# Second scores seven units behind the first, and the work around them one unit later

**Profiler page.** One profiled execution on the slowest core, in us unless ns is written; L12 is line 12 of the kernel. 1 busy time (PEld: TensorE's weight loads), 2 busy tenths in 40 slices (PEclk: granted clock), 3 DMA queues, 4 the chain that ended last, 5 costly groups with the idle time before them and its releaser, 6 DMA issues. The chain is left out here.

```text
span 1023.2 us, 18935 instructions
## 1 busy us (share of the span) xinstructions
PE 878.9 (86%) x6400; PEld 628.8 (61%) x6400; DVE 758.5 (74%) x1143; ACT 419.2 (41%) x862; POOL 395.7 (39%) x391
## 2 busy tenths in 40 slices
PE   1687888888888888794599999999989999999996
PEld 0566776776777777663366666666647666666652
DVE  6455777777777777661589999999935797777775
ACT  2224555555565555453133333433334333333220
POOL 1445666666666666622145555545520000000000
PEclk9997999999999999996789999999998999999999
DMA  5245444444444444421811111111100000000000
GB/s 151 75 127 172 130 136 134 135 135 133 136 140 139 144 131 134 136 62 35 226 40 54 54 54 50 52 54 51 43 1 1 1 10 11 11 1 10 10 11 21
DMA packets 81030, 80.53 MB, mean 79 GB/s; under 512 B 10041, under 2 KB 69849, under 8 KB 80761
## 3 DMA queue, kind: packets, MB, share of 16 engines
q1 hardware_dynamic: 80442, 79.41, 27.3%
q10 hardware_dynamic: 512, 0.13, 0.1%
HBM read 41.62 MB, written 23.07 MB: 63 GB/s over the span
## 5 line engine op out<-in xcount | busy, mean ns | idle before, releaser
L1062 POOL TENSOR_TENSOR e<-e,rden_d 128x1024 f32<-128x1024 f32 x64 | 122.6, 1915 | 140.3 <-DVE rden_d L1146 140.3
L637 DVE TENSOR_REDUCE mx<-score 128x6 f16<-128x768 f32 x128 | 123.1, 962 | 55.7 <-PE score L807 55.2
L468 ACT ACTIVATE pt<-score 128x768 f32<-128x768 f32 x128 | 103.7, 810 | 104.0 <-PE score L791 104.0
L1367 ACT ACTIVATE ec<-lg_c 128x512 f32<-128x512 f32 x128 | 76.6, 599 | 130.5 <-PE lg_c L1433 130.5
L1248 PE MATMUL xacc<-e,xd 128*128 128x512 f32 x256 | 121.7, 597 | 1.1 <-DVE raw L1179 0.8
L1460 PE MATMUL yps<-ec,yt 128*128 128x512 f32 x256 | 116.1, 599 | 5.8 <-DVE ec L1391 5.8
L390 POOL TENSOR_SCALAR_AFFINE_SELECT pt<-pt 128x512 f32<-128x512 f32 x128 | 81.4, 637 | 99.2 <-ACT pt L468 99.1
L654 DVE TENSOR_TENSOR prod<-proj,rope 128x512 f32<-128x512 f32 x128 | 87.7, 685 | 32.8 <-PE proj L776 31.9
L1086 ACT ACTIVATE e<-lg 128x1024 f32<-128x1024 f32 x64 | 65.5, 1024 | 109.7 <-PE lg L1232 109.7
L1155 DVE TENSOR_REDUCE md<-lg 128x32 f32<-128x1024 f32 x64 | 78.3, 1223 | 22.3 <-PE lg L1222 21.3
L1383 DVE TENSOR_TENSOR esum<-esum,ec 128x512 f32<-128x512 f32 x112 | 77.2, 690 | 12.9 <-ACT ec L1367 7.2
(11 more groups left out here) (171 smaller groups left out, 1881.6 us busy)
## 6 DMA issues: line engine op xcount, KB each, us to landing
ks<-rope_d SPq DMA_DIRECT2D x96, 128.0 KB
qs<-rope_d SPq DMA_DIRECT2D x96, 128.0 KB
rope_d<-rh SPq DMA_DIRECT2D x64, 128.0 KB
rope_d<-rl SPq DMA_DIRECT2D x64, 128.0 KB
xth<-xT2h SPq DMA_DIRECT2D x64, 64.0 KB, 1.8
xtl<-xT2l SPq DMA_DIRECT2D x64, 64.0 KB, 1.9
xd<-xn SPq DMA_DIRECT2D x64, 64.0 KB, 1.9
ks<-content_d SPq DMA_DIRECT2D x96, 32.0 KB
```

The source lines that it names most:

```text
L468: act.activation(pt[:, (u // 2) % 2, at:at + 2, :], score[:, 0:2, 0:384], ACT.Exp, scale=SCALE).then_inc(exp_done, 1)
L637: dve.tensor_reduce(mx[:, half, :, at:at + 3:2].rearrange("p b e -> p e b"), score[:, 2:4, 0:384].rearrange("p e (b t) -> p e b t", b=3), ...
L1062: pool.tensor_tensor(w, w, rden[:, r % 2, :].unsqueeze(2) .broadcast_to([128, HALF_E, SLOTS]), ALU.mult).then_inc(scaled, 1)
```

**Timings so far.**

| | before |
|---|---|
| median of three runs | 1025.15 us (1011.93 to 1033.03) |
| profiled execution | 1024.86 us, span 1023.2 us |
| mean granted TensorE clock | 0.97 of full speed |
| TensorE matmul busy | 878.9 us, 86% of the span |
| VectorE busy | 758.5 us, 74% |
| ScalarE busy | 419.2 us, 41% |
| GpSimd busy | 395.7 us, 39% |

**Reference program.**

```python
x = x + attn(layernorm(x)); x = x + experts(layernorm(x))
# attn
kv_c = rmsnorm(x @ W_kv) * g_kv                  # rank 32
q_c = x @ W_q                                    # rank 64
k = concat(heads(kv_c @ W_kdec), rope(heads(x @ W_krope)))    # 16 heads, 8 + 32
q = concat(heads(q_c @ W_qdec), rope(heads(q_c @ W_qrope)))
v = heads(kv_c @ W_vdec)
attn = softmax(causal(q @ k.T / sqrt(40)))
out = (attn @ v) @ W_o
```

**Patch.** Second scores are made seven units behind the first. One unit later than before are: the weighing by the values (even to odd units), the latents (unit 2 to 3), their copy, square, scale and transpose, the value projection and the content projection (unit 7 to unit 0 of the next step), the turn of the attention output and the output projection. The normalised x of the second layer norm is written by ScalarE straight to its place, where it was written to a staging tile and moved by a DMA. The two halves of the maxima are turned into the same PSUM place. Increments of semaphores that nothing waits for are gone. No matmul is added or removed.

```diff
@@ attention, tiles
-        xn2 = sb("xn2", [128, TILES, D])
+        xn2 = sb("xn2", [128, TILES, D + 1])
...
-        turned = [post[0:8, 0:128].bitcast(F16), pre[0:8, 0:128].bitcast(F16)]
+        turned = post[0:8, 0:128].bitcast(F16)
...
         def weighed(s):
-            return (-1, s + 2) if s < 6 else (0, s - 6)
+            return (-1, s + 1) if s < 7 else (0, 0)
@@ sync
                     if has[1]:
+                        send_lo(k + 1, nxt, 0, 0)
+                        send_hi(k + 1, nxt, 0, 1)
                         wait(sp, proj_read, 9 * (k + 1) + CONTENT + 1)
...
-                        send_lo(k + 1, nxt, 0, 0)
-                        send_hi(k + 1, nxt, 0, 1)
                         send_lo(k + 1, nxt, 0, 1)
...
-                    if has[-2]:
-                        wait(sp, xn2_ready, k - 1)
-                        sp.dma_start(xn2[:, bass.ds(2 * (k - 2), 2), :],
-                                     xn2s[:, :, 0:D]).then_inc(xn2_kept, 16)
@@ scalar
-                        if s == 7 and has[-1]:
-                            wait(act, pv_done, 4 * k)
-                            wait(act, o_ps, k - 1)
-                            act.activation(accs[:, :], acc[:, :], ACT.Copy).then_inc(accs_ready, 1)
                         exps(s)
-                        if s == 0 and has[1]:
-                            rotary_hi(k + 1, 1, 0)
-                        if s == 0 and has[-1]:
-                            maxima_out(k - 1, 1 - par, 1)
...
+                        if s == 0:
+                            if has[-1]:
+                                maxima_out(k - 1, 1 - par, 1)
+                            if has[1]:
+                                wait(act, proj_done, 9 * (k + 1) + CONTENT + 1)
+                                wait(act, content_out, 32 * (k + 1))
+                                act.activation(ch[:, :], proj[:, :],
+                                               ACT.Copy).then_inc(content_hi, 1)
+                                rotary_hi(k + 1, 1, 0)
...
+                            if has[-1]:
+                                wait(act, pv_done, 4 * k)
+                                wait(act, o_ps, k - 1)
+                                act.activation(accs[:, :], acc[:, :],
+                                               ACT.Copy).then_inc(accs_ready, 1)
@@ vector
+                        if s == 0 and has[1]:
+                            wait(dve, content_hi, k + 2)
+                            dve.tensor_tensor(cl[:, :], proj[:, :], ch[:, :],
+                                              ALU.subtract).then_inc(proj_read, 1)
...
-                        if s == 7 and has[2]:
-                            wait(dve, content_hi, k + 3)
-                            dve.tensor_tensor(cl[:, :], proj[:, :], ch[:, :],
-                                              ALU.subtract).then_inc(proj_read, 1)
@@ tensor
                         keys_by_queries(s)
                         if has[0]:
                             queries_by_keys(s)
-                        if s == 0 and has[-1]:
-                            turn_maxima(k - 1, 1)
+                        if s == 0:
+                            if has[-1]:
+                                wait(pe, xT2l_ready, k - 2)
+                                turn_maxima(k - 1, 1)
+                            if has[0]:
+                                wait(pe, kvl_ready, k + 2 if has[1] else k + 1)
+                                for i in range(2):
+                                    ins = pe.matmul(pre[:, T + 128 * i:T + 128 * i + 128],
+                                                    lkv[par][:, 128 * i:128 * i + 128],
+                                                    wkcv[:, 1, :], start=True, stop=True)
+                                ins.then_inc(v_ps, 1)
+                            if has[1]:
+                                project(k + 1, 1 - par, CONTENT)
+                            if has[-2]:
+                                wait(pe, accs_ready, k - 1)
+                                wait(pe, mT_ready, 2 * k if has[-1] else 2 * BATCH)
+                                wait(pe, xT2l_ready, k - 2)
+                                for i in range(2):
+                                    for half in range(2):
+                                        at = T * half + 128 * i
+                                        to = T * i + 128 * half
+                                        ins = pe.transpose(post[:, to:to + 128],
+                                                           accs[:, at:at + 128], ident[:, :])
+                                ins.then_inc(o_ps, 1)
                         if s == 4 and has[0]:
+                            wait(pe, x2_ready, k - 1)
                             turn_maxima(k, 0)
-                        if s % 2 == 0 and has[-1]:
-                            if s == 0:
+                        if s % 2 == 1 and has[-1]:
+                            if s == 1:
                                 wait(pe, v_ready, k)
                                 wait(pe, accs_ready, k - 1)
                             weigh(s // 2)
...
+                        if s == 1 and has[-2]:
+                            wait(pe, outn_ready, k - 1)
+                            turn_two(post[:, 0:T], lambda i: outn[:, 128 * i:128 * i + 128], oT_ps)
+                        if s == 3 and has[2]:
+                            wait(pe, xTl_ready, k + 3)
...
                             project(k + lead, (par + lead) % 2, m)
-                        if s == 0 and has[-2]:
-                            wait(pe, outn_ready, k - 1)
-                            turn_two(post[:, 0:T], lambda i: outn[:, 128 * i:128 * i + 128], oT_ps)
...
+                        if s == 2 and has[-2]:
                             wait(pe, outT_ready, k - 1)
...
-                        if s == 7 and has[2]:
-                            project(k + 2, par, CONTENT)
```

More of the change, by code:

```diff
@@ L228, in attention, with steps @@
         FIRST, LAST = -3, BATCH + 1
-        def steps(eng, step):
-            def has(k):
-                return {lead: 0 <= k + lead < BATCH for lead in range(-2, 4)}
+        def steps(step):
             for k in range(FIRST, LAST + 1):
-                step(k, k % 2, k // 2, has(k))
+                step(k, k % 2, {lead: 0 <= k + lead < BATCH for lead in range(-3, 4)})
         def weighed(s):
-            return (-1, s + 2) if s < 6 else (0, s - 6)
+            return (-1, s + 1) if s < 7 else (0, 0)
         def unit_heads(u):
@@ L254, in phi_chunk @@
         def phi_chunk(k, s):
-            return PHI_AT.index((k, s)) if isinstance(k, int) and (k, s) in PHI_AT else None
+            return PHI_AT.index((k, s)) if (k, s) in PHI_AT else None
         CHUNKS = [(0, 0), (0, 1), (1, 0), (1, 1), None, (0, 2), (0, 3), (1, 2), (1, 3)]
@@ L333, in step @@
                                          ).then_inc(content_out, 16)
[L334 to L335 removed]
                         send_lo(k + 1, nxt, 0, 1)
[L337 removed]
+                        if k == -1:
                             sp.wait_ge(filled, 4)
@@ L408, in rest @@
                                            ALU.subtract).then_inc(rope_lo, 1)
-                    if isinstance(k, int) and k == -2:
+                    if k == -2:
                         pool.wait_ge(cast, 3)
@@ L413, in step @@
                     for s in range(8):
-                        if s == 3 and has[-2]:
+                        if s == 4 and has[-2]:
                             inverse_root(rstd2, var2, var2_ready, rstd2_ready, k - 1)
-                        if s == 4 and has[2]:
+                        if s == 5 and has[2]:
                             inverse_root(rkv, skv, skv_ready, rkv_ready, k + 3)
@@ L483, in maxima_out @@
                         wait(act, m_in, 16 * (turn - 1))
-                        act.activation(mT[half][:, :], turned[half][:, :],
+                        act.activation(mT[half][:, :], turned[:, :],
                                        ACT.Copy).then_inc(mT_ready, 1)
@@ new lines, in step @@
+                        if s == 1:
+                            if has[0]:
+                                wait(act, v_ps, k + 1)
+                                wait(act, pv_done, 4 * (k - 1))
+                                for c in range(2):
+                                    ins = act.activation(
+                                        vp[par][:, :, c, :, 16 * c:16 * c + 8],
+                                        pre[:, T:].rearrange("p (i c h d) -> p i c h d", i=2, c=2,
+                                                             h=8)[:, :, c], ACT.Copy)
+                                ins.then_inc(v_ready, 1)
+                            if has[-2]:
+                                wait(act, oT_ps, k - 1)
+                                wait(act, y_ps, k - 2)
+                                act.activation(outT[:, :], post[:, 0:T],
```

(134 more changed lines are left out.)

120 lines of the change are left out of this document (35 added, 85 removed).

**Estimate beforehand.** TensorE was taken to set the attention's pace. 3.3 us a batch of removed waits less 0.6 gave 2.7 us, 38 us over some 14 batches; less a third, 1000 us, range 980 to 1026.

**After the run.** Run time went up by 6.9%.

The changed kernel takes 1086.75 us (median of 10 runs, 1084.52 to 1094.76) against 1022.16 us for the kernel before on the same chips (10 runs, 1011.66 to 1036.54). The ratio is 1.069, 95% interval 1.064 to 1.074: it is slower by about 65 us. All of the loss lies in the attention stage: the last turn of the attention output starts at 536.8 us of the span, 472.8 us before.

The account below looks back on a forecast made before the run.

Parts of the forecast that it names:

- Four waits would go, 3.3 us a batch: Attention, TensorE: scores work put into four waits removes 32.7 us in ten batches, 3.3 us each.
- I charge 0.6 us a batch more: Attention: content's wait grows, as only the output's transposes (about 0.6 us) stand before the next projection; 0.6 us a batch.
- a third off the gain: Attention: a third off 38 us, for new waits from VectorE and the serial scores and maxima, and a longer drain.
- The rival: Unit 0 becomes a serial chain, removed waits return, 0.6 us added in 16 batches: 1035 us; no chance of its own given.
- The store of normalised x: Second layer norm's store disappears, but TensorE did not wait for it; no gain counted.

**Why the prediction was wrong.**

The prediction was 1000 us (980 to 1026); measured were 1086.75 us, slower by 6.9%.

**Main cause.** The attention works through one batch element a step, and each step has eight units. The change moved work on TensorE to units in which the other three engines, each running in its own fixed order, were not ready with what it needs. TensorE's idle time grew from 4.3 to 7.1 us a step, nearly all of the growth between unit 7 and unit 0. After that idle stretch its clock was granted at half speed for some 6.7 us in every full step, which cost another 2.4 us. The step went from 25.4 to 30.6 us. With three reorderings on VectorE, GpSimd and ScalarE, and every move on TensorE kept, the kernel took 1006.8 us, faster than the kernel before at 1023.7 us beside it.

Point by point:

- **Four waits would go, 3.3 us a batch. Right.** The waits for the low part of x, the transfer of the maxima, the rotary product before content and the normalised output vanished from the trace, and they stayed away in the kernel with all three orders mended, which came out at 1006.8 us, near the forecast 1000. So these waits were really removed, and the new ones hid it. What the three orders would have given the kernel before was not run, so the nearness to 1000 does not confirm the forecast's sum.
- **"I charge 0.6 us a batch more" for new waits. The step that failed.** It counted one new wait, content's, and worked out its length from TensorE's own order alone; for waits that it did not name it took a third off the gain, some 0.9 us a batch. Content's wait grew by 1.0 us (0.4 to 1.4), because ScalarE copied content only after it had normalised x, copied the sums, done the exponentials, copied the maxima and issued their transfer. Three waits were not seen. The weighing, moved to odd units, needs the mask of the even unit, in which GpSimd did a 1.27 us add first: 1.0 us twice a step. The turn of the maxima, now in the same PSUM place as the transposed x, waits for the last piece of VectorE's unit 7: 1.7 us. The turn of the output waits for the copy of the maxima: 0.9 us. In all, 5.6 us a step of new and grown waits (2.0, 1.7, 0.9 and 1.0) stood against 0.6 and the third; the scores' wait for VectorE's maxima added some 0.6 us more.
- **The clock was not in the sum.** The forecast took the granted clock of 1.00 of the kernel before as given. Filling the idle time of unit 0 with repeats of matmuls, with the value projection moved ahead there and no other engine's order changed, held the clock at 1.00 in the attention and shortened the step from 30.6 to 28.2 us: 2.4 us of the 5.2 us loss.
- **The rival was named, and sized too small.** "Unit 0 becomes one serial chain of maxima, content, copy, subtraction and projection" is the place where most of it happened. Its 1035 us had the removed waits come back and 0.6 us a batch added; the masks in units 5 and 7 and the half clock made it 1087.
- **The store of normalised x** was said not to matter; nothing in the two traces' waits of TensorE speaks against that, and no run put it back.

Why no single mend is enough: putting the rotary product of unit 7 last in VectorE's order left 1047.2 us, putting GpSimd's mask ahead of its add 1044.7, copying content ahead of the maxima and normalising x later on ScalarE 1055.4, making the content in unit 7 again 1047.5, and VectorE's and GpSimd's orders together 1040.7. Each shortened the waits, but the clock still fell, in nearly every step or, with the content back in unit 7, in some. With VectorE's and GpSimd's orders mended TensorE idled 4.0 us a step, less than before the change, yet in the step looked at 3.2 us of it lay within 5.6 us, and the matmuls of a step took 23.3 us instead of 21.1. Only the third order, which cut the idle time to 2.9 us, brought the clock back to 0.99 and the busy time to 21.5 us.

What stays open: the lag of seven was not run alone, the three orders were not run in the kernel before, and the single gains were not priced apart from the clock that each also changed. Nor was it set apart how much of the chain comes from VectorE's small instructions that lasted as long as GpSimd's beside them (last section).

**What to carry to other kernels.**

When work is moved to another slot of a static schedule, follow it on every engine that feeds it: read, for the new slot, which instruction that engine does just before the one needed, and what that one waits for. Sum the idle time by place, not only in total: TensorE idling 4 us a step in many small gaps kept its full clock here, while nearly the same idle time packed behind one chain cost 2 us more in half clock. If a move looks right by the waits it removes but the time rises, mend the orders of the other engines together before it is dropped: each alone left the kernel 20 us or more slower than the kernel before the change, the three together made it 17 us faster than that kernel.

**What the runs showed of the hardware.**

The clock's price was not expected. In one step of the changed kernel, a stretch of 4.5 us in which TensorE was busy for 1.68 us was followed by 6.7 us at a granted clock of 0.50, in which single matmuls of 128x256 took 0.41 us instead of 0.28.

A small instruction of VectorE whose inputs lie in SBUF can last until a large one of GpSimd beside it ends. The maximum of two 128x8 tiles, 188 ns on average in the kernel before (125 to 425 us), took 792 ns in the changed kernel; in one step there it began at 257.99 and ended at 258.50 us, when GpSimd's masks ended (258.48), and the shift of 128x2 began at 260.69 and ended at 261.56 us, when GpSimd's add ended (261.54). On average this shift took 419 ns in the kernel before and 736 ns in the changed one. These two have two inputs in SBUF; the scaling that makes the variance has one, and in the kernel before it took between 168 and 722 ns. The products and subtractions with an input in PSUM were not stretched: the subtraction that makes the low part of the content took 0.69 us before and after. The Trainium skill's page "GPSIMD Engine Reference", section "1. Specifications", says that GpSimd shares its SBUF interfaces with VectorE and contends with VectorE instructions that have two SBUF inputs or run in a 2-port perf mode; the trace agrees for two inputs, with 792 against 188 ns, and no run here shows in which mode the scaling ran.
